# Layer 2 of a two-layer attention tower: the mask product cut to two triangular blocks and put behind the score products

### What does this kernel compute?

```python
# layer 1: 16 heads of 16, window 128
scores = jnp.einsum('bhqd,bhkd->bhqk', Q, K) / jnp.sqrt(jnp.float32(dk))
allowed = (j <= i) & (i - j < WINDOW)
scores = jnp.where(allowed[None, None], scores, NEG_INF)
attn = jax.nn.softmax(scores, axis=-1)
...
# layer 2: 16 heads of 16, 4 key/value heads, causal
scores = jnp.einsum('bqhd,bkhd->bhqk', q, k) * scale
causal = jnp.tril(jnp.ones((S, S), dtype=bool))
scores = jnp.where(causal[None, None], scores, jnp.finfo(scores.dtype).min)
probs = jax.nn.softmax(scores, axis=-1)
attn = jnp.einsum('bhqk,bkhd->bqhd', probs, v).reshape(B, S, NH * HD)
x = x + jnp.einsum('bso,ho->bsh', attn, wo)
...
# experts: eight, two per token
for e in range(E):
    g = jax.nn.silu(h @ w1.T) * (h @ w3.T)
    out = out + jnp.einsum('tf,hf->th', g, w2[e]) * wfull[:, e:e + 1]
```

### What was edited?

In layer 1 nothing changes. In layer 2 the mask product no longer comes first over the whole of a head's scores. The two score products come first, each with `start` set, and the mask product follows: one product of 256 columns whose moving operand and destination are two blocks of 128 columns, 258 columns apart in the row scores and 256 apart in the turned scores. These are the two blocks on the diagonal; in the rest of the computed scores of layer 2 the mask is 0 everywhere.

```diff
+            def blocks(columns, step):
+
+                return bass.AP(columns.tensor, columns.offset, [list(columns.ap[0]), [step, 2], [1, P]])
+
             def scores(i, s, a, p):
...
                     o = bank[2 * (p % 2) + u]
-                    pe.matmul(o[:, 0:SC], identb[:], mask_s[:, a], start=True, stop=False)
+                    if a == 0:
+                        pe.matmul(o[:, 0:SC], identb[:], mask_s[:, a], start=True, stop=False)
                     pe.matmul(o[:, 0:QC], qst[a][:, place_of(h), 0:P], kst[a][:, place_kv(h, a), 0:QC],
-                              start=False, stop=False)
+                              start=(a == 1), stop=False)
                     ins = pe.matmul(o[:, QC:SC], qst[a][:, place_of(h), P:2 * P], kst[a][:, place_kv(h, a), :],
-                                    start=False, stop=True)
+                                    start=False, stop=(a == 0))
+                    if a == 1:
+                        ins = pe.matmul(blocks(o[:, 2:SC], KC), identb[:], blocks(mask_s[:, a, 2:SC], KC),
+                                        start=False, stop=True)
                 ins.then_inc(sem("s"), 1)
...
             def scores_T(i, s, a, p):
...
-                    pe.matmul(o[:, 0:TC], identb[:], mask_t[:, a], start=True, stop=False)
+                    if a == 0:
+                        pe.matmul(o[:, 0:TC], identb[:], mask_t[:, a], start=True, stop=False)
                     pe.matmul(o[:, 0:2 * P], kst[a][:, place_kv(h, a), 2:P + 2], qst[a][:, place_of(h)],
-                              start=False, stop=False)
+                              start=(a == 1), stop=False)
                     ins = pe.matmul(o[:, 2 * P:TC], kst[a][:, place_kv(h, a), P + 2:KC], qst[a][:, place_of(h), P:2 * P],
-                                    start=False, stop=True)
+                                    start=False, stop=(a == 0))
+                    if a == 1:
+                        ins = pe.matmul(blocks(o[:, 0:TC], 2 * P), identb[:], blocks(mask_t[:, a], 2 * P),
+                                        start=False, stop=True)
                 ins.then_inc(sem("st"), 1)
```

### Where does the old version spend its time?

The page is one execution under the profiler, slowest core; times in us unless marked ns, Lnnn a source line. Parts: engine busy times, 40 slices in busy tenths (PEclk is TensorE's granted clock), DMA queues, the critical chain, the costliest instruction groups (busy, mean ns, idle before and its releaser), DMA issues.

```text
span 1838.0 us, 28875 instructions
## 1 busy us (share of the span) xinstructions
PE 1424.6 (78%) x8999; PEld 1094.7 (60%) x9000; DVE 838.8 (46%) x2778; ACT 497.8 (27%) x881; POOL 408.3 (22%) x568
## 2 busy tenths in 40 slices
PE   1466788887887888888888787877651999999994
PEld 0145556656656565565665666666540788888884
DVE  4223365545544555555554465546326233333331
ACT  0002322432223322332223322332224222222221
POOL 5000111121111211111112111121124233333332
PEclk9568998999998989999899998999765999999997
DMA  3032423233223332323312343222153232323234
GB/s 104 6 104 71 113 65 106 74 99 112 68 84 92 109 101 69 101 77 103 119 53 84 102 111 89 75 68 55 51 205 140 55 52 46 52 47 52 49 49 115
DMA packets 74729, 152.76 MB, mean 83 GB/s; under 512 B 14953, under 2 KB 53498, under 8 KB 70202
## 3 DMA queue, kind: packets, MB, share of 16 engines
q1 hardware_dynamic: 60314, 130.76, 24.7%
q0 software_dynamic: 14304, 20.53, 6.1%
HBM read 96.99 MB, written 56.27 MB: 83 GB/s over the span
## 4 chain that ended last, share of the span: by engine, by line
PE 60%; DVE 16%; issue 8%; DMA 6%; ACT 3%; POOL 2%; SPq 2%; DVEq 0%; ACTq 0%; POOLq 0%
PE bank L1060 5%; PE unit L1060 5%; PE bank L840 5%; PE unit L950 5%; PE bank L862 4%; PE bank L921 4%; PE bank L872 4%; PE unit L891 4%; DVE mx L1267 3%; PE unit L1075 3%; PE unit L894 3%; PE unit L951 3%; PE bank L1075 3%; DMA qst<-mT 3%; PE bank L965 3%
## 5 line engine op out<-in xcount | busy, mean ns | idle before, releaser
L891 PE MATMUL unit<-mask_s,identb 128*128 128x388 bf16 x512 | 189.1, 369 | 133.9 <-DVE mx L1267 74.8
L706 ACT ACTIVATE prob<-unit 128x768 f32<-128x768 f32 x256 | 197.3, 810 | 91.0 <-PE unit L953 89.0
L892 PE MATMUL unit<-kst,qst 128*128 128x130 f32 x512 | 201.9, 394 | 0.0
L950 PE MATMUL unit<-mask_t,identb 128*128 128x384 bf16 x512 | 175.1, 342 | 33.4 <-DMA qst<-mT 33.2
L951 PE MATMUL unit<-qst,kst 128*128 128x256 f32 x512 | 197.4, 425 | 0.0
L894 PE MATMUL unit<-kst,qst 128*128 128x258 f32 x512 | 186.8, 365 | 0.0
L1267 DVE TENSOR_REDUCE mx<-unit 128x2 f32<-128x516 f32 x256 | 175.0, 683 | 0.0
L891 PEld LDWEIGHTS unit<-mask_s,identb 128*128 128x128 bf16 x512 | 53.1, 104 | 169.1 <-DVE mx L1267 83.8
L1265 DVE COPY scls<-unit 128x4 f32<-128x4 f32 x256 | 40.8, 159 | 224.9 <-PE unit L894 223.5
L380 POOL TENSOR_TENSOR idle<-small 128x1 f32<-128x1 f32 x159 | 30.2, 190 | 417.2 <-DMA acc<-yo,orow 170.0
L689 ACT ACTIVATE yT<-bank 128x512 f32<-128x512 f32 x80 | 47.7, 597 | 259.0 <-PE bank L854 258.9
(11 more groups left out here) (252 smaller groups left out, 2682.4 us busy)
## 6 DMA issues: line engine op xcount, KB each, us to landing
qst<-qd SPq DMA_DIRECT2D x128, 256.0 KB
kst<-kd SPq DMA_DIRECT2D x64, 258.0 KB, 6.9
qd<-qhl SPq DMA_DIRECT2D x32, 512.0 KB, 2.8
xin<-in_x SPq DMA_DIRECT2D x32, 384.0 KB, 4.0
xt<-hs SPq DMA_DIRECT2D x72, 132.0 KB, 2.1
kd<-khl SPq DMA_DIRECT2D x16, 516.0 KB, 3.1
w13l<-in_w SPq DMA_DIRECT2D x4, 2048.0 KB, 15.5
kst<-kd SPq DMA_DIRECT2D x64, 64.5 KB, 4.2
```

What stands on the lines that cost most here:

```text
L706: act.activation(prob[p % 4][:], unit[p % 2][:, :, 0:TC], ACT.Exp).then_inc(sem("exp"), 1)
L891: pe.matmul(o[:, 0:SC], identb[:], mask_s[:, a], start=True, stop=False)
L892: pe.matmul(o[:, 0:QC], qst[a][:, place_of(h), 0:P], kst[a][:, place_kv(h, a), 0:QC], start=False, stop=False)
L950: pe.matmul(o[:, 0:TC], identb[:], mask_t[:, a], start=True, stop=False)
```

### How long did it take before?

| what | value |
|---|---|
| median of 3 runs | 1832.14 us (1830.32 to 1832.68) |
| the profiled execution's own time | 1839.83 us |
| its span | 1838.0 us |
| mean granted clock of TensorE | 0.903 of full speed |
| busy: TensorE products, weight loads | 1424.6 us (78%), 1094.7 us (60%) |
| busy: VectorE, ScalarE, GpSimd | 838.8 us (46%), 497.8 us (27%), 408.3 us (22%) |
| chain that ended last, by engine | TensorE 60%, VectorE 16%, "issue" 8%, DMA 6%, ScalarE 3% |
| the same by line, row scores | mask L891 4%, second product L894 3% |
| the same by line, turned scores | mask L950 5%, first product L951 3% |
| the same by line, row maxima | L1267 3% |

### What happened to the run time?

Change in run time: +1.9%.

The changed kernel takes 1867.84 us (median of 4 runs, 1867.13 to 1869.12), the kernel before 1832.41 us (4 runs, 1830.32 to 1834.37). The ratio is 1.019, with an interval of 1.0166 to 1.0215: 35 us slower, where 13 us less were forecast. Its median was then 1836.25 us beside the first four of them and 1830.62 us beside the last two; each ratio is to that kernel before and comes with its interval.

The account below looks back on a forecast made before the run. TensorE, near its column rate, was taken to be mostly on the path where the change acts. Gross gains of 9 and 12 us, less 8 us for exposed weight loads, left 13 us: 1819.5 us, range 1810 to 1830.

Parts of the forecast that it names:

- the step that failed: Row scores, layer 2: where VectorE's maxima end part of the waits, a shorter product only makes TensorE wait longer; no cost.
- The local gain: Row-score and turned heads of layer 2: fewer mask columns give back about 0.06 us a head at TensorE's column rate.
- The share on the path: Layer 2: about 60% of row scores and 80% of turned scores on the path, giving 9 and 12 us gross.
- The deduction for the exposed weight load: Layer 2 scores: long load first after waits costs 3 us, loads showing behind shorter products 5 us; 8 together.
- the one route to a slower kernel: Layer 2 scores: two-part product as slow as 384 columns, 0.12 us load exposed in 100 pairs; 1844 us; slower 0.05.

Follow-up runs that it names:

- the first four of them: Row scores alone changed, 1867.88 us; mask product moved behind but whole, 1853.0; useless products added to the changed kernel, 1830.17, and to the kernel before, 1834.25.
- the last two: Mask product moved behind but whole, with useless products in the gaps, 1844.96 us; turned scores alone changed from the kernel before, 1841.81 us.

### Why was the prediction wrong?

The prediction said 1819.5 us, in a range of 1810 to 1830; the changed kernel took 1867.84 us, and the kernel before 1832.41. In what follows a stretch is one image's attention of one layer; 16 stretches are of layer 1 and 16 of layer 2, and only those of layer 2 were changed.

**The main cause is TensorE's clock, and the step that failed is the one that priced longer waits at nothing.** The prediction said that where VectorE's maxima end TensorE's waits in the row scores, a shorter product only makes TensorE wait longer. It did, and the longer waits were not free. With 132 columns less per head TensorE is idle for longer in three gaps of a layer 2 stretch (two of them grew from 1.50 and 1.34 us to 1.71 and 1.43 us), and the granted clock fell from 2.4 to 1.2 GHz in the row scores of 6 of 7 like stretches instead of 3. Longer waits and more falls come with the missing columns of the row scores, and not with the new order: with the mask product moved behind but kept whole, and also with the turned scores alone changed, the waits are those of before (1.50 and 1.32 to 1.34 us) and the clock fell in 3 of the 7. In the changed kernel a stretch with a fall of 6.8 us took 38.8 us, one without a fall 36.4. Over the whole profiled execution TensorE stood at the lower clock for 433 us instead of 357. At 2.4 us for 6.8, an estimate from these two stretches, the 76 us more would cost 27 us; the two profiled executions differ by 28 us (1866.4 and 1838.0).

The proof is the run in which TensorE was given useless work: six products of 388 columns in each of the three gaps brought the changed kernel from 1867.84 to 1830.17 us, with the clock at full speed in the row scores of all seven stretches. The kernel before with the same useless work took 1834.25 us, so with the gaps filled the 35 us are gone. The useless work acts through the clock alone as far as the profiles show, because a stretch that met no fall takes the same with and without it (36.42 and 36.43 us in the changed kernel, 36.60 and 36.60 in the kernel before). The executions that were not profiled agree. The changed kernel, and one with the change in the row scores alone (1867.88 us), had a mean granted clock of 0.881 to 0.898 in all of their eight executions; the kernel before, when it was timed again, had 0.902 to 0.921 in 37. The forecast had no term for the clock, though the page before showed it at 0.903, below full speed.

The Trainium skill, "TensorE: Matmul & The Clock Gate", section "A second HAM failure mode: psum-queue depth-cycling", describes a kernel whose short idle times between groups of products make the clock swing between its two levels. The trace here agrees: the waits ahead of a fall were 1.71 and 1.43 us.

**The local gain was right.** A head was to come about 0.06 us sooner, and the product in two parts was to run at the rate of a whole one. Row-score heads went from 0.41 to 0.35 us and turned ones from 0.35 to 0.30 us.

**The share on the path was too high.** It was taken from the shares of the chain that ended last: 60% of the row scores' gain and 80% of the turned scores', 21 us before deductions. In stretches at full clock, with the new order in both, cutting the mask product to 256 columns takes 37.07 us down to 36.42, which is 16 x 0.65 = 10 us, half of the forecast. After the cost of the order a stretch went from 36.60 to 36.42 us, which is 16 x 0.18 = 3 us where 13 were forecast. The change in the turned scores alone already gives 36.40 us, so in the row scores gain and cost together gave nothing: VectorE was busy for 5.47 of the first 5.61 us of a stretch there. The chain's share by line told who was last at a step, not that the step would move when made shorter. In the turned scores of a stretch at full clock TensorE gained 0.17 us up to the seventh pair of heads, ahead of which it now waits for GpSimd's rotary step, and nothing from there to the next stretch (3.32 and 3.31 us), where it waits for ScalarE's exponentials.

**The deduction for the exposed weight load was about right in size at full clock.** It was put at 8 us. With the mask product moved behind the score products but kept whole, a stretch at full clock takes 37.07 us, 0.47 more than before, 7.5 us over 16. How much of it is the weight load was not measured apart from the rest of the order, so that the two numbers agree may be luck. Whole executions with this order lost more, as the next part says. The load was the core of the one route to a slower kernel that the prediction named, which assumed besides that the two-part product would take as long as the whole one; that did not happen.

**How the parts add up, with and without falls.** The ratios to the kernel before set the order and the columns apart. The order alone, with the mask product whole, cost 1.05% (1853.0 us), and 0.84% when the gaps were filled in it and in the kernel before (1844.96 against 1834.25 us). The order thus costs 15 to 19 us either way. Cutting the columns on top of it took the ratio from 1.0105 to 1.019, some 16 us slower, with the gaps open, and from 1.0076 to 0.9974, some 19 us faster, with the gaps filled; the intervals of these ratios are 0.2 to 0.4 points to each side. So it is the worth of the missing columns that turned round with the clock.

**What stays open.** The order alone has an interval of 0.66 to 1.44% over the kernel before, more than the 7.5 us of the stretches at full clock; its only profile is of its fastest execution. With the gaps filled it was still some 15 us above the kernel before with the gaps filled, of which the profiles show 8. The change in the turned scores alone took 1841.81 us (0.14 to 0.67% slower), although it makes layer 2 shorter. Its profile has less time at the lower clock than that of the kernel before (318 against 357 us), and its layer 1 stretches take longer (628.1 us against 612.5, one profile of each); why was not tried. Nor does the mean clock tell one execution of a kernel from another: the changed kernel took 1868.21 us at 0.884 and 1867.46 us at 0.898. What decides whether the clock falls in a given stretch is open too: in the kernel before, stretches with the same waits of 1.50 and 1.34 us met a fall or none.

### What carries over to other kernels?

Where another engine sets the pace, taking work from TensorE may give nothing; here it also cost, because the granted clock fell more often. Look at the granted clock stretch by stretch before and after, and compare stretches at the same clock to see what a change is worth by itself. If the clock falls in stretches where TensorE waits, a few products into a free bank, placed in the wait, are a cheap test of whether the clock is the cause. A share of the chain is not yet a gain (here 21 us were counted from it, and 10 came): before it is counted, see which engine is busy all through that stretch.

### What did the runs show of the hardware?

Adding 18 useless products per image made the changed kernel 38 us faster (1867.84 to 1830.17 us). In the kernel before the same products gave nothing that can be measured (ratio 0.9992). Not all of the falls went: in the profile of the changed kernel with the useless products layer 2 took 37.7 us less than without them, at 51.0 us of lower clock in place of 154.7, while the untouched layer 1 took 12.5 us more, at 146.2 us of lower clock in place of 131.4. And a matrix product whose operand and destination are two blocks of 128 columns, 258 apart, ran at the pace of the whole one: 132 columns less made a head 0.06 us shorter, about 2.2 columns per ns, which is also the pace of a head of the turned scores before (768 columns in 0.35 us).
